# Low-rank FFN of a two-layer transformer block: normalisation of x on ScalarE instead of GpSimd, output bias added in PSUM

### Which function is being tuned?

```python
x = x + tanh(g_xattn[0]) * L0_xattn(layernorm(x), ctx, ...)
x = x + tanh(g_ffn[0])   * L0_experts(layernorm(x), ...)
x = x + tanh(g_xattn[1]) * L1_xattn(layernorm(x), ctx, ...)
xn = (x - mean(x)) / sqrt(var(x) + 1e-5)
P = xn @ U1                       # 256 -> 64
H = gelu(P @ V1 + b1)             # 64 -> 1024
Q = H @ U2                        # 1024 -> 64
x = x + tanh(g_ffn[1]) * (Q @ V2 + b2)
```

### Which lines change?

ScalarE computes `fxn` with one Identity activation for each tile (scale and bias are columns of one value per row), two tiles at chunk 4 and two at chunk 6 of a group. GpSimd keeps the reciprocal roots and makes the bias column -mean/root with two more small operations. The bias b2 is held as fp16 (high part in 64 rows, low part in the other 64) and enters each V2 product as one more matmul with a matrix of 0.25. ScalarE's conversion of the weights moves from step T-3 to T-4.

```diff
-        fct = view(region_b, GT * D, [GT, D])
+        quarter = view(region_b, GT * D, [P], F16)
+        fbias16 = view(region_a, f_o + 6344, [D], F16)
+        XN_AT = (4, 6)
 # gpsimd
+                    nc.gpsimd.tensor_tensor(frs[:, 1, tiles], fmv[:, tiles, 0], frs[:, 0, tiles], ALU.mult).then_inc(s_frs, 1)
+                    pool.wait_ge(s_frs, 4 * k + 3)
+                    nc.gpsimd.tensor_scalar(frs[:, 1, tiles], frs[:, 1, tiles], -1.0, None, ALU.mult).then_inc(s_frs, 1)
-                def group(g, k):
-                    four = bass.ds(g * GT, GT)
-                    x4 = x_res[:, four, :]
-                    wait(pool, s_fxn, g)
-                    pool.wait_ge(s_fag, T if k == 3 else GT * (k + 1))
-                    nc.gpsimd.tensor_tensor(fct, x4, fmv[:, four, 0:1].to_broadcast([P, GT, D]),
-                                            ALU.subtract).then_inc(s_fct, 1)
-                    pool.wait_ge(s_fct, g + 1)
-                    wait(pool, s_ftx, 2 * g)
-                    pool.wait_ge(s_frs, 2 * k + 2)
-                    nc.gpsimd.tensor_tensor(fxn, fct, frs[:, 0, four].unsqueeze(2).to_broadcast([P, GT, D]),
-                                            ALU.mult).then_inc(s_fxn, 1)
-                    pool.wait_ge(s_fwl, 5)
-                    nc.gpsimd.tensor_tensor(x4, x4, fbias.unsqueeze(1).to_broadcast([P, GT, D]),
-                                            ALU.add).then_inc(s_fba, 1)
 # scalar
+                    nc.scalar.activation(fbias16, fbias, ACT.Copy, scale=AS).then_inc(s_fw, 1)
+                def xn(g, pair, k):
+                    act.wait_ge(s_frs, 4 * k + 4)
+                    wait(act, s_ftx, 2 * g + (pair - 1))
+                    for j in range(2):
+                        t = bass.ds(g * GT + (2 * pair + j), 1)
+                        nc.scalar.activation(fxn[:, 2 * pair + j, :], x_res[:, t, :].rearrange("p a d -> p (a d)"),
+                                             ACT.Identity, bias=frs[:, 1, t], scale=frs[:, 0, t]).then_inc(s_fxn, 1)
+                        if nxt2 and f in XN_AT:
+                            xn(g + 2, XN_AT.index(f), 3 if prev else 2)
+                def first_xn():
+                    for pair in range(2):
+                        xn(0, pair, 0)
+                def second_xn():
+                    rank_hi(0)
+                    for pair in range(2):
+                        xn(1, pair, 1)
-                return {T - 3: weights, T - 2: first_x, T: lambda: rank_hi(0)}, rest
+                return {T - 4: weights, T - 3: first_xn, T - 2: first_x, T: second_xn}, rest
 # vector
-                    dve.wait_ge(s_fba, g + 1)
-                    nc.vector.tensor_scalar(fbias, fbias, gtanh[:, 3:4], None, ALU.mult).then_inc(s_fwl, 1)
+                    low = slice(P // 2, P)
+                    nc.vector.scalar_tensor_tensor(out=fbias16[low], in0=fbias[low], scalar=AS, in1=fbias16[low],
+                                                   op0=ALU.mult, op1=ALU.subtract).then_inc(s_fwl, 1)
+                    nc.vector.memset(quarter, 0.25).then_inc(s_fwl, 1)
 # tensor
-                    pe.wait_ge(s_fxn, g + 1)
+                    pe.wait_ge(s_fxn, GT * g + (2 * pair + 2))
+                        o = two_outputs(g, pair)[:, j, :]
+                        nc.tensor.matmul(o, quarter, fbias16, start=True, stop=False)
                         for n, (pq, pw) in enumerate(((0, 0), (1, 0), (0, 1))):
-                            last = nc.tensor.matmul(two_outputs(g, pair)[:, j, :], fq[:, pq, at:at + P],
-                                                    V2s[:, pw, :], start=(n == 0), stop=(n == 2))
+                            last = nc.tensor.matmul(o, fq[:, pq, at:at + P], V2s[:, pw, :], start=False, stop=(n == 2))
```

More of the change, by code:

```diff
@@ L1557, in flamingo_kernel @@
         fhh = view(region_a, 4 * GN, [FC, 2, GN], F16)
-        assert f_o + 6344 <= 16384 and 2 * GT * D + NG * GN // 2 <= vw_word
+        assert f_o + 6344 + D // 2 <= 16384 and 2 * GT * D + NG * GN // 2 <= vw_word
         fxn = view(region_b, 0, [GT, D])
-        fct = view(region_b, GT * D, [GT, D])
+        quarter = view(region_b, GT * D, [P], F16)
+        fbias16 = view(region_a, f_o + 6344, [D], F16)
         rank_s = view(region_b, 2 * GT * D, [NG, GN], F16)
@@ L1575, in flamingo_kernel @@
         s_frs = sem("ffn_rstd")
-        s_fct = sem("ffn_centred")
         s_fxn = sem("ffn_xn")
-        s_fba = sem("ffn_out_bias_added")
         s_ftx = sem("ffn_x_transposed")
@@ L1654, in reciprocal_roots @@
                                             ALU.add).then_inc(s_frs, 1)
-                    pool.wait_ge(s_frs, 2 * k + 1)
+                    pool.wait_ge(s_frs, 4 * k + 1)
                     nc.gpsimd.tensor_tensor(frs[:, 0, tiles], frs[:, 1, tiles], minus_half.to_broadcast([P, n]),
                                             ALU.pow).then_inc(s_frs, 1)
-                def group(g, k):
-                    four = bass.ds(g * GT, GT)
-                    x4 = x_res[:, four, :]
-                    wait(pool, s_fxn, g)
-                    pool.wait_ge(s_fag, T if k == 3 else GT * (k + 1))
-                    nc.gpsimd.tensor_tensor(fct, x4, fmv[:, four, 0:1].to_broadcast([P, GT, D]),
-                                            ALU.subtract).then_inc(s_fct, 1)
-                    pool.wait_ge(s_fct, g + 1)
-                    wait(pool, s_ftx, 2 * g)
-                    pool.wait_ge(s_frs, 2 * k + 2)
-                    nc.gpsimd.tensor_tensor(fxn, fct, frs[:, 0, four].unsqueeze(2).to_broadcast([P, GT, D]),
-                                            ALU.mult).then_inc(s_fxn, 1)
-                    pool.wait_ge(s_fwl, 5)
-                    nc.gpsimd.tensor_tensor(x4, x4, fbias.unsqueeze(1).to_broadcast([P, GT, D]),
-                                            ALU.add).then_inc(s_fba, 1)
+                    pool.wait_ge(s_frs, 4 * k + 2)
+                    nc.gpsimd.tensor_tensor(frs[:, 1, tiles], fmv[:, tiles, 0], frs[:, 0, tiles], ALU.mult).then_inc(s_frs, 1)
+                    pool.wait_ge(s_frs, 4 * k + 3)
+                    nc.gpsimd.tensor_scalar(frs[:, 1, tiles], frs[:, 1, tiles], -1.0, None, ALU.mult).then_inc(s_frs, 1)
                 def start(g):
                     reciprocal_roots(g, slice(GT * g, GT * (g + 1)), GT)
-                    group(g, g)
                 def rest():
@@ L1681, in rest @@
                     reciprocal_roots(3, slice(3 * GT, T), T - 3 * GT)
-                    with pool.Fori(3, NG) as g:
-                        group(g, 3)
                 return {T - 3: lambda: start(0), T - 1: lambda: start(1)}, rest
@@ L1795, in weights @@
                 def weights():
-                    dve.wait_ge(s_fw, 4)
+                    dve.wait_ge(s_fw, 5)
                     for lo, r, hi in ((U1s[:, 1], U1r, U1s[:, 0]), (V1s[:, 1], V1r, V1s[:, 0]),
@@ L1897, in first_rank @@
                 def first_rank():
-                    pe.wait_ge(s_fwl, 4)
+                    pe.wait_ge(s_fwl, 6)
                     pe.wait_ge(attention1["exp_done"], H * T)
```

### What did one profiled run look like?

The page is one execution under the profiler, slowest core; times in us unless marked ns, Lnnn a source line. Parts: engine busy times, 40 slices in busy tenths (PEclk is TensorE's granted clock), DMA queues, the critical chain, the costliest instruction groups (busy, mean ns, idle before and its releaser), DMA issues. The chain is left out here.

```text
span 1295.6 us, 29480 instructions
## 1 busy us (share of the span) xinstructions
PE 1131.1 (87%) x8900; PEld 904.9 (70%) x8901; DVE 947.4 (73%) x1803; ACT 667.7 (52%) x1798; POOL 630.1 (49%) x688
## 2 busy tenths in 40 slices
PE   6699999964149999999999999987999999976777
PEld 4478888842039989888888898774677777753333
DVE  4799999887955555555555554265999999978997
ACT  2499999747413333233333322343666666646665
POOL 4677777567511111111111111045899999664540
PEclk9799999987559999999999999997999999989999
DMA  5250000065013111111111122221111111000001
GB/s 168 90 172 2 1 1 2 1 223 168 0 49 98 49 49 49 49 49 49 49 49 46 44 48 56 87 60 34 34 33 33 33 33 34 9 1 1 33 33 66
DMA packets 51179, 67.34 MB, mean 52 GB/s; under 512 B 6708, under 2 KB 41648, under 8 KB 50993
## 3 DMA queue, kind: packets, MB, share of 16 engines
q1 hardware_dynamic: 44209, 47.69, 11.5%
q0 software_dynamic: 6912, 18.88, 5.4%
HBM read 47.95 MB, written 18.61 MB: 51 GB/s over the span
## 5 line engine op out<-in xcount | busy, mean ns | idle before, releaser
L1299 ACT ACTIVATE work<-banks,b_cols 128x256 f32<-128x256 f32 x312 | 131.0, 471 | 300.5 <-PE banks L1237 300.5
L572 ACT ACTIVATE work<-banks,nmax 128x77 f32<-128x77 f32 x1024 | 228.9, 388 | 0.2
L1237 PE MATMUL banks<-work,region_a 128*128 128x256 f16 x1872 | 226.1, 275 | 0.9 <-DVE work L1310 0.9
L1252 PE MATMUL banks<-region_b,work 128*128 x1872 | 223.3, 273 | 0.0
L691 PE MATMUL banks<-region_b,work 128*128 128x256 f16 x1920 | 221.2, 273 | 1.9 <-DVE x_res L511 1.9
L691 PEld LDWEIGHTS banks<-region_b,work 128*128 128x128 f16 x1920 | 188.4, 98 | 24.3 <-DVE work L499 1.5
L1237 PEld LDWEIGHTS banks<-work,region_a 128*128 x1872 | 184.1, 99 | 24.2 <-issue 1.2
L1252 PEld LDWEIGHTS banks<-region_b,work 128*128 128x128 f16 x1872 | 181.5, 98 | 20.3
L1317 DVE CAST work<-work 128x512 f16<-128x512 f32 x156 | 66.3, 425 | 152.1 <-ACT work L1299 152.1
L1203 POOL COPY idx_ring<-slot_token 128x2 int32 (+1 forms) x41 | 7.5, 183 | 334.6 <-PE banks L1226 308.0
L625 POOL TENSOR_TENSOR work<-work,srec 128x1232 f32<-128x1232 f32 x64 | 143.8, 2246 | 35.4 <-DVE srec L545 35.4
(11 more groups left out here) (221 smaller groups left out, 1773.4 us busy)
## 6 DMA issues: line engine op xcount, KB each, us to landing
ys<-work SPq DMA_DIRECT2D x39, 256.0 KB, 2.1
region_a<-in_L_ffn_W SPq DMA_DIRECT2D x31, 256.0 KB, 2.8
region_b<-in_L_ffn_W SPq DMA_DIRECT2D x7, 1024.0 KB, 7.3
x_res<-in_x SPq DMA_DIRECT2D x4, 1024.0 KB, 11.0
xs<-region_b SPq DMA_DIRECT2D x8, 512.0 KB, 3.7
out<-x_res SPq DMA_DIRECT2D x8, 512.0 KB, 2.9
wkv_early<-in_L_xattn_w_kv SPq DMA_DIRECT2D x6, 256.0 KB, 3.3
work<-xs,idx_ring POOLq DMA_INDIRECT x80, 2.8
```

The source lines that it names most:

```text
L572: nc.scalar.activation(S[:, par, h * SK:(h + 1) * SK], pS[:, b, at:at + SK], ACT.Exp, bias=nmax[:, par, h:h + 1], scale=softmax_scale).the ...
L1237: last = nc.tensor.matmul(banks[:, b, (f % 2) * TT:(f % 2) * TT + TT], wA[:, bass.ds(e, 1), o:o + P].rearrange("p a m -> p (a m)"), xgT[:, ...
L1252: last = nc.tensor.matmul(pY[:, s, :], hh[:, b, ph, k, s * P:(s + 1) * P], wB[:, bass.ds(e, 1), o:o + D].rearrange("p a m -> p (a m)"), st ...
L1299: nc.scalar.activation(hf[:, b % 2, k * TT:(k + 1) * TT], banks[:, b, k * TT:(k + 1) * TT], ACT.Gelu, bias=b1f[:, bass.ds(e * FC + (2 * b ...
```

### What were the times without the change?

| | before |
|---|---|
| median of three runs | 1297.07 us |
| profiled execution, its own time | 1297.37 us |
| its span | 1295.6 us |
| PE busy over the span | 1131.1 us (87%) |
| DVE busy | 947.4 us (73%) |
| ACT busy | 667.7 us (52%) |
| POOL busy | 630.1 us (49%) |
| mean granted TensorE clock | 0.947 |

### Did it help?

The edit hardly moved the run time (-0.28%).

The changed kernel takes 1294.47 us (median of 19 runs), the kernel before 1297.1 us (19 runs): ratio 0.9972, 95% interval 0.9961 to 0.9983. That is 2.6 us less, a quarter of what was forecast, and 1294.47 us lies above the range. The runs go from 1287.35 to 1296.11 us.

The account below looks back on a forecast made before the run. No engine full: the FFN was taken to run at the pace of a loop through TensorE, ScalarE's gelu and VectorE's `h_lo`, slowed by GpSimd. Terms: -15.5 + 4 + 1 + 1 = about -10 us, giving 1286.5 us, range 1279 to 1292.

Parts of the forecast that it names:

- The 14 us: FFN groups 0 to 4: removing three large GpSimd operations gives back up to 4 x 3.49 = 14 us.
- the balance of the last attention steps: Last attention steps: 1 us gain from VectorE's dropped bias scaling against 1 to 3 us loss at T-3; near zero.
- slower case: FFN activations cost 1.7 us a group, T-3 stall 5 us, only half of 14 us returns: 1300 us; slower 0.04.
- the first group's gain: First FFN group: removing the large GpSimd operations gives back some 1.5 us more.
- The normalising on ScalarE: FFN loop: four added activations a group, 0.7 us of their 1.7 us on the loop, about 4 us for six groups.
- The "at most 0.43 us" of a conversion: FFN, ScalarE: each added activation takes at most 0.43 us, taken from a conversion of the same size.
- The bias matmuls: FFN, TensorE: four added bias matmuls a group cost 0.1 us a group, about 1 us in all.

### Why was the prediction wrong?

**The direction and the mechanism held.** The prediction said that GpSimd isn't on the FFN's loop, but slows VectorE's `h_lo`, and that taking its three large operations out would give back up to 14 us over four groups. `h_lo` now never takes more than 0.694 us (2.379 us before), and with GpSimd kept busy on data that nobody reads a group took 19.03 us instead of 13.31 us: it is contention, not waiting for a result. The 14 us were the right size: VectorE's busy time in the four groups fell by 14.1 us, from 56.53 to 42.41 us. And with ScalarE's normalising left out of the loop four groups took 49.27 us against 62.07 us before, 12.8 us less, and the bias matmuls add four times 0.22 us, so 13.7 us in all. The stretch ahead of these groups gained 3.1 us where 1.5 us were counted.

**The step that failed is the balance of the last attention steps, "near zero": 1 us of gain against 1 to 3 us of loss. It was a loss of 6 us, and this is the main cause of the small gain.** That is 5 us of the 8 us between forecast and result. The forecast had such a stall, at 5 us, only in its slower case. Of the 6 us, 4.3 us were lost at step T-3 and 1.3 us at T-4, where the weight conversion now stands. At step T-3 ScalarE's queue has the normalising of group 0 ahead of the next tile's exponentials. It waits 5.69 us for GpSimd's roots and works 2.08 us; TensorE, which needs the exponentials, stands for 6.45 us. With these four activations moved one step later, and nothing else changed, the stretch from T-3 to T-2 took 9.84 us instead of 16.60 us and the kernel 1287.75 us, ratio 0.9922 (0.9891 to 0.9953) to the kernel before, which took 1300.21 us beside it, against 0.9972 (0.9961 to 0.9983) for the change as made. That is near the 1286.5 us forecast, in part by luck: the two terms below were too small, and so was the first group's gain. (One of the 19 runs of the change as made took 1287.35 us too, at a mean granted clock of 0.951 against 0.942 to 0.946 in the others; there is no trace of it, so why is open.)

The trace of the kernel before held most of this price. The pow, the operation by which GpSimd makes the roots, began 3.0 us after the point where ScalarE became free, and took 1.88 us: 4.9 us of waiting, not 1 to 3 us. Behind it came the two operations that the change adds (0.7 us of work) and the 2.08 us of activations, and all of it stood ahead of the exponentials, where the weight conversion had stood for 2.1 us. It showed the clock's part too, smaller: after waits of 0.79 and 2.25 us at this step, TensorE ran 3.20 us at a granted clock of 0.54. In the changed kernel, after standing for 6.45 us, it ran the next stretch (4.58 us) at a granted clock of 0.50, the 1.2 GHz level, and twelve matmuls took 4.78 us. With the activations one step later they took 2.51 us, at a granted clock of 1.00 over that step. The prediction has no term for this.

**Two terms of the sum were right in kind and too small.**
- The normalising on ScalarE was counted at 0.7 us a group on the loop, 4 us in all. Leaving it out of the loop shortened a group by 0.99 us, five times over about 5 us; the sixth time, in the loop's first pass, it cost 0.1 us. The "at most 0.43 us" of a conversion was no upper bound: an activation with scale and bias from memory takes 0.59 us, or 0.52 us each when four follow one another. And ScalarE, busy for 40.49 us of 62.07 us before, is now busy for 47.35 us of 53.24 us.
- The bias matmuls were counted at 1 us, from no row. They took 0.22 us a group for five groups, and 0.9 us at the end of the FFN: 2 us.

The prediction's sums are loose as well. Its terms add up to -9.5 us, which gives 1287.6 us and not 1286.5 us. Those of its slower case (7 us of the 14 us come back, 10.2 us of activations, 5 us of stall, the other terms as they were) give some 1304 us and not 1300 us. Neither changes the finding.

**Not settled:** the last stretch took 12.89 us in the profiled execution of the change and 11.19 us in that of the kernel with only the four activations moved, which does the same work there. In the former the granted clock was 0.87 and TensorE was busy for 7.03 us with its 36 matmuls, in the latter 0.91 and 5.34 us. Whether the change as made often meets this drop, or did so in the execution that was profiled, wasn't tried. So of the 2.4 us that the last stretch lost, 0.7 us are the bias and 1.7 us go with TensorE's slower matmuls in that one execution.

Summed by what was measured: 12.0 us gained up to group 4 (contention less normalising and bias), 6.0 us lost in the attention's last steps, 3.7 us lost behind group 4: 2.3 us are left, by one trace of each kernel.

### What carries over to other kernels?

Work moved to another engine brings its wait with it: everything behind it in that engine's queue waits too, so a moved instruction belongs where its input is ready, and its price is the wait to the last operation that it needs plus its own time, not the longest operation in between. What GpSimd costs is read from how long VectorE's instructions take beside it, not from who waits for GpSimd. When a slow neighbour is removed, the next engine sets the pace, here ScalarE in part: of 1.75 us of normalising a group, 0.99 us landed on the loop, where 0.7 us had been counted by the idle time that ScalarE had before.

### What did the runs show of the hardware?

GpSimd stretched above all the VectorE instructions that read two tensors from SBUF. With four GpSimd additions of about 2.05 us each put into a group, one `h_lo` took up to 2.30 us instead of 0.69 us. In the same microseconds, VectorE's operations with an input in PSUM kept their 0.67 to 0.69 us. Operations with one SBUF input were not all spared: in the kernel before, one of 16 casts from SBUF to SBUF took 1.07 us beside a GpSimd addition, where the median is 0.42 us. The Trainium skill, page "GPSIMD Engine Reference", section Specifications, says that GpSimd's SBUF interfaces are shared with VectorE, with contention for VectorE instructions that have two SBUF inputs or run in a 2-port perf mode. The traces here agree on the two inputs; which mode the cast ran in they do not show. The Trainium skill, page "SBUF — State Buffer", section Terms, says that the loser "fully blocks" for the whole instruction. An `h_lo` of 2.30 us is its own 0.69 us and 1.6 us more, less than one addition, which agrees with that but doesn't prove it.

An activation of 128 x 256 with scale and bias from memory took 0.59 us (median of 32), the conversion of the same size, with a constant scale and fp16 output, 0.43 us: 0.16 us more for the two operands. Four such activations in a row took 2.08 us, as they overlap. The Trainium skill, page "ScalarE: Activation LUTs", section "What ACT_TABLE_LOAD costs", gives about 93 ns for each such operand, so 0.19 us for two (an estimate from that figure); the traces agree in direction and nearly in size.
